# Expert tiles of a mixture-of-experts kernel: two result banks, 47 tiles instead of 48, a fused 256-wide product with a sum on VectorE, weight casts on GpSimd and copies on ScalarE

## The diff under test

- The second product of a tile goes into one of two banks in turn, and ScalarE copies every tile to SBUF; VectorE copies none. The stores use 3 buffers for 4.
- The number of tiles is 47, the bound of the sum of the rounded-up tile counts, where it was 48.
- The first product: high and low parts of the rows lie side by side, so that 4 products are 256 wide (high weights by both) and 4 are 128 wide (low weights by high rows). VectorE adds the two halves out of PSUM into SBUF, and both Gelus read SBUF, the second in place and behind the first.
- GpSimd casts the expert weights (high parts), with 3 buffers for 2. The gathers take their indices straight from `xrow`, so VectorE's small copies of them are gone.
- The loops of the stage are unrolled on all engines.
- The decay and bonus vectors come in 2 transfers instead of 8 and are transposed by TensorE into PSUM instead of by VectorE.

```diff
@@ -50,9 +50,10 @@
     HOLD = NCH - 14
     TAIL_QUADS = (2, 0, 1, 3)
     RING = 3
+    YB = 3
     BR = 96
     TPE = NTOK // P
-    SLOT_TILES = 2 * NTOK // P + E
+    SLOT_TILES = (2 * NTOK + E * (P - 1)) // P
     TROWS = E * TPE + SLOT_TILES
     EPS = 1e-5
     TH = T // 2
@@ -116,13 +117,13 @@
         w1_raw = sb("w1_raw", [P, RING, KC, P], where=ring_mem)
         ring_mem.close()
         routed_mem = ExitStack()
-        xghi = sb("xghi", [P, 2, KC, P], f32r, routed_mem)
-        xglo = sb("xglo", [P, 2, KC, P], f32r, routed_mem)
-        e1hi = sb("e1hi", [P, 2, KC, P], f32r, routed_mem)
-        e1lo = sb("e1lo", [P, 2, KC, P], f32r, routed_mem)
+        xgp = sb("xgp", [P, 2, KC, 2, P], f32r, routed_mem)
+        xghi, xglo = xgp[:, :, :, 0], xgp[:, :, :, 1]
+        e1hi = sb("e1hi", [P, 3, KC, P], f32r, routed_mem)
+        e1lo = sb("e1lo", [P, 3, KC, P], f32r, routed_mem)
         rf = sb("rf", [P, 2, P], where=routed_mem)
         rhi = sb("rhi", [P, 2, P], f32r, routed_mem)
-        ysb = sb("ysb", [P, 4, D], where=routed_mem)
+        ysb = sb("ysb", [P, YB, D], where=routed_mem)
         rlo = sb("rlo", [P, 2, P], f32r, routed_mem)
         routed_mem.close()
         sb("rings", [P, 9 * RING * D])
...
@@ -249,7 +249,7 @@
         CBT0, RANK0 = 128, 256
         t_bank = [misc, up[0]]
         r_bank = [up[1], up[2]]
-        y_bank = acc[0]
+        y_bank = [acc[0], acc[1]]
         x_in = [sem(f"x_in{q}") for q in range(NQ)]
...
@@ -492,13 +464,9 @@
             for c in (HOLD, HOLD + 1):
                 load_w2(c, c, c % CH)
-            def store_y(s, static):
-                sp.wait_ge(rye[static % 2], y_taken(s, static))
-                sp.dma_start(y_tiles[s], ysb[:, static % 4]).then_inc(yst[static % 4], 16)
-            with sp.Fori(0, SLOT_TILES // 4) as i:
-                for j in range(4):
-                    store_y(4 * i + j, j)
+            for s in range(SLOT_TILES):
+                sp.wait_ge(rye, s + 1)
+                sp.dma_start(y_tiles[s], ysb[:, s % YB]).then_inc(yst[s % YB], 16)
             for c in range(HOLD, NCH):
...
@@ -614,8 +582,13 @@
                     .then_inc(rank_ps, 1)
+            pe.wait_ge(pcon.sem, pcon.at(0, "id"))
+            pe.wait_ge(uw_in, 16 * 2)
+            nc.tensor.transpose(misc[:, 0:2 * CB], wu[:].rearrange("b g c -> b (g c)"),
+                                ident[0:2 * CB, 0:2 * CB]).then_inc(uw_ps, 1)
             pe.wait_ge(pcon.sem, pcon.at(0, "tri"))
             pe.wait_ge(c_in, 16 * 10)
+            pe.wait_ge(tab.sem, tab.at(0, "wu"))
             nc.tensor.transpose(misc[:, 0:CH], b1_rows[:], ident[0:CH, 0:CH]).then_inc(b1_ps, 1)
             pe.wait_ge(b1_ok, 1)
             for tb in range(TB):
@@ -672,71 +645,59 @@
                     pe.wait_ge(rt.sem, rt.at(TB * (q + 1) - 1, "rank"))
                     gate_product(q + 1)
-            def routed_T(s, static):
-                i = static % 2
-                pe.wait_ge(g_in[static % 4], 16 * ((s - static) // 4 + static // 4 + 1))
+            def routed_T(s):
+                i = s % 2
+                pe.wait_ge(g_in[s % 4], 16 * (s // 4 + 1))
                 need(pe, rxh, s - 1)
                 need(pe, rxl, s - 1)
                 for k in range(KC):
-                    last = nc.tensor.transpose(t_bank[i][:, P * k:P * k + P], xg[:, static % 4, P * k:P * k + P],
+                    last = nc.tensor.transpose(t_bank[i][:, P * k:P * k + P], xg[:, s % 4, P * k:P * k + P],
                                                ident[:])
                 last.then_inc(rT, 1)
-            def routed_up(s, static):
-                i = static % 2
+            def routed_up(s):
+                i = s % 2
                 pe.wait_ge(rxh, s + 1)
                 pe.wait_ge(rxl, s + 1)
                 pe.wait_ge(r1hi, s + 1)
                 pe.wait_ge(r1lo, s + 1)
-                need(pe, rhh, s - 1)
-                need(pe, rff, s - 1)
+                need(pe, rsm, s - 1)
                 for k in range(KC):
-                    last = splits(r_bank[i][:, 0:P], (e1hi[:, i, k], e1lo[:, i, k]), (xghi[:, i, k], xglo[:, i, k]),
-                                  k == 0, k == KC - 1)
+                    both = xgp[:, i, k].rearrange("p a n -> p (a n)")
+                    nc.tensor.matmul(r_bank[i][:, 0:2 * P], e1hi[:, s % 3, k], both, start=k == 0, stop=False)
+                for k in range(KC):
+                    last = nc.tensor.matmul(r_bank[i][:, 0:P], e1lo[:, s % 3, k], xghi[:, i, k], start=False,
+                                            stop=k == KC - 1)
                 last.then_inc(rup, 1)
-            def routed_down(s, static):
-                i = static % 2
-                e = pe.value_load(rvT[0:1, bass.ds(s, 1)], min_val=0, max_val=E - 1)
+            def routed_down(s):
+                i = s % 2
+                e = pe.value_load(rvT[0:1, s:s + 1], min_val=0, max_val=E - 1)
                 pe.wait_ge(rhh, s + 1)
                 pe.wait_ge(rhl, s + 1)
-                if not isinstance(s, int) or s:
-                    pe.wait_ge(rye[(static - 1) % 2], y_taken(s - 1, static - 1))
-                splits(y_bank[:], (rhi[:, i], rlo[:, i]), (e2hi[:, e], e2lo[:, e]), True, True).then_inc(ry, 1)
+                need(pe, rye, s - 1)
+                splits(y_bank[i][:], (rhi[:, i], rlo[:, i]), (e2hi[:, e], e2lo[:, e]), True, True).then_inc(ry, 1)
             pe.wait_ge(tvec.sem, tvec.at(0))
             pe.wait_ge(h_hi, HOLD)
             pe.wait_ge(h_full, HOLD)
-            routed_T(0, 0)
-            routed_T(1, 1)
-            routed_up(0, 0)
+            routed_T(0)
+            routed_T(1)
+            routed_up(0)
             pe.wait_ge(r2hi, E)
             pe.wait_ge(r2lo, E)
-            pe.wait_ge(acc_free, TB * (NQ - 1) + 1)
-            NL = SLOT_TILES // 4 - 1
-            for s in range(4):
-                routed_T(s + 2, s + 2)
-                routed_up(s + 1, s + 1)
-                routed_down(s, s)
-            with pe.Fori(1, NL) as it:
-                for j in range(4):
-                    s = 4 * it + j
-                    routed_T(s + 2, j + 2)
-                    routed_up(s + 1, j + 1)
-                    routed_down(s, j)
-            for s in range(4 * NL, SLOT_TILES):
+            pe.wait_ge(acc_free, TB * (NQ - 1) + len(y_bank))
+            for s in range(SLOT_TILES):
                 if s + 2 < SLOT_TILES:
-                    routed_T(s + 2, s + 2)
+                    routed_T(s + 2)
                 if s + 1 < SLOT_TILES:
-                    routed_up(s + 1, s + 1)
-                routed_down(s, s)
-            pe.wait_ge(rhh, SLOT_TILES)
-            pe.wait_ge(rff, SLOT_TILES)
-            pe.wait_ge(rye[0], SLOT_TILES // 2)
-            pe.wait_ge(rye[1], SLOT_TILES // 2)
+                    routed_up(s + 1)
+                routed_down(s)
+            pe.wait_ge(rsm, SLOT_TILES)
+            pe.wait_ge(rye, SLOT_TILES)
             up_product(HOLD, HOLD, NQ - 1)
             up_product(HOLD + 1, HOLD + 1, NQ - 1)
             last_chunks(step, until=NCH - 2)
@@ -850,10 +811,9 @@
                 nc.scalar.copy(cbT[:, tb], misc[0:BR, CBT0:CBT0 + P]).then_inc(cbt_ok, 1)
             nc.scalar.preload_act_table_set("natural_log_exp_and_others")
-            for g in range(GB):
-                act.dma_start(wu[32 * g:32 * g + CB], decay.rearrange("(b p) -> b p", p=32)).then_inc(uw_in, 16)
-                act.dma_start(wu[32 * g + CB:32 * g + 2 * CB], bonus.rearrange("(b p) -> b p", p=32))\
-                    .then_inc(uw_in, 16)
+            for at, vector in ((0, decay), (CB, bonus)):
+                act.dma_start(wu[at:at + CB], vector.rearrange("(b o p) -> b o p", o=1, p=32)
+                              .broadcast_to([CB, GB, 32])).then_inc(uw_in, 16)
             tables_first()
             wkv_exp(0)
             tables_late()
@@ -906,40 +866,44 @@
             act.wait_ge(w2_hi, HOLD)
             act.wait_ge(h_full, HOLD)
-            def routed_w1(s, static):
-                e = act.value_load(rvT[0:1, bass.ds(s, 1)], min_val=0, max_val=E - 1)
-                need(act, rup, s - 1)
-                nc.scalar.copy(e1hi[:, static % 2], ew1_sb[:, e]).then_inc(r1hi, 1)
-            def routed_x(s, static):
-                i = static % 2
+            def routed_x(s):
+                i = s % 2
                 act.wait_ge(rT, s + 1)
                 need(act, rup, s - 1)
                 nc.scalar.copy(xghi[:, i], t_bank[i][:].rearrange("p (k n) -> p k n", k=KC)).then_inc(rxh, 1)
-            def routed_h(s, static):
-                i = static % 2
-                b = bslot[:, bass.ds(s, 1)]
+            def routed_h(s):
+                i = s % 2
+                b = bslot[:, s:s + 1]
                 act.wait_ge(tvec.sem, tvec.at(0))
-                act.wait_ge(rup, s + 1)
+                act.wait_ge(rsm, s + 1)
                 need(act, ry, s - 1)
```

(143 more changed lines are left out.)

## The computation

```python
x = x + wkv(w, u, layernorm(x), ctx)          # 16 x 128 x 512
xf = layernorm(x).reshape(2048, 512)
gates = softmax(xf @ gate_w + gate_b)
topv, topi = jax.lax.top_k(gates, 2)
combine = jnp.sum(jax.nn.one_hot(topi, 16) * topv[..., None], axis=1)
h = gelu(jnp.einsum('nd,edh->neh', xf, ew1) + eb1)
eo = jnp.einsum('neh,ehd->ned', h, ew2) + eb2
routed = jnp.einsum('ned,ne->nd', eo, combine)
hs = gelu(jnp.einsum('nd,sdh->snh', xf, sw1) + sb1[:, None, :])
shared = jnp.einsum('snh,shd->nd', hs, sw2) + jnp.sum(sb2, axis=0)
x = x + (shared + routed)
```

## Baseline

| | us |
|---|---|
| median of 3 executions (968.39 to 969.45) | 969.3 |
| profiled execution, its time | 971.24 |
| profiled execution, its span | 969.6 |
| first transposes of the routed stage | start at 727.45 |
| first product of the shared experts behind the stage | starts at 884.57 |
| PE busy | 863.2 (89%) |
| DVE busy | 653.1 (67%) |
| ACT busy | 496.4 (51%) |
| POOL busy | 152.6 (16%) |
| between 760 and 880 us: PE, DVE, ACT, POOL busy per 10 us | about 8.4, 6.3, 6.6, 3.3 |

### Profiler output for the unedited kernel

How to read it: one execution, slowest core, us unless ns; L and a number is a source line. 1 busy time by engine, 2 the same in 40 slices (tenths; PEclk the granted TensorE clock), 3 DMA queues, 4 the chain that set the end, 5 groups by cost and what they waited for, 6 DMA issues and landing times.

```text
span 969.6 us, 15991 instructions
## 1 busy us (share of the span) xinstructions
PE 863.2 (89%) x4182; PEld 718.7 (74%) x4183; DVE 653.1 (67%) x1372; ACT 496.4 (51%) x877; POOL 152.6 (16%) x175
## 2 busy tenths in 40 slices
PE   0019999999999999999999999999998888888997
PEld 0017888887788888878888888788888777777886
DVE  5997868754677777656877765457655666664674
ACT  3516565543456563444565634435534666664441
POOL 1010000011200000211000011202222333332750
PEclk9999999999999999999999999999997999999999
DMA  7222333359553333863332255656852555556975
GB/s 177 55 84 79 109 99 97 92 90 182 95 153 105 97 95 100 165 134 110 109 109 88 88 100 128 183 153 132 191 158 91 171 173 168 167 163 223 294 224 182
DMA packets 121313, 131.09 MB, mean 135 GB/s; under 512 B 10006, under 2 KB 83798, under 8 KB 120748
## 3 DMA queue, kind: packets, MB, share of 16 engines
q1 hardware_dynamic: 112220, 105.06, 40.7%
q0 software_dynamic: 8784, 25.37, 8.8%
q10 hardware_dynamic: 256, 0.02, 0.0%
HBM read 107.17 MB, written 23.24 MB: 135 GB/s over the span
## 4 chain that ended last, share of the span: by engine, by line
PE 84%; DVE 5%; issue 3%; DMA 2%; ACT 1%; SPq 1%; ACTq 1%; POOL 0%; DVEq 0%; POOLq 0%
PE up L530 14%; PE up L531 14%; PE up L532 14%; PE acc L575 11%; PE acc L571 11%; PE acc L572 11%; PE acc L530 2%; DMA w_raw<-in_L_ffn_sw 2%; PE misc L681 1%; PE acc L532 1%; PE acc L531 1%; PE up L681 1%; ACTq L910 1%; DMA wu<-in_L_xattn_u 1%; SPq L419 1%
## 5 line engine op out<-in xcount | busy, mean ns | idle before, releaser
L530 PE MATMUL up<-xs,w1hi 128*128 128x512 f32 x512 | 203.7, 398 | 7.0 <-ACT xs L839 6.1
L532 PE MATMUL up<-xs,w1lo 128*128 128x512 f32 x512 | 200.2, 391 | 0.0
L531 PE MATMUL up<-xs,w1hi 128*128 128x512 f32 x512 | 199.9, 390 | 0.0
L571 PE MATMUL acc<-w2hi,hhi 128*128 128x512 f32 x504 | 196.1, 389 | 0.0
L572 PE MATMUL acc<-w2lo,hhi 128*128 128x512 f32 x504 | 196.1, 389 | 0.0
L777 ACT ACTIVATE hhi<-up,b_col 128x512 fp32r<-128x512 f32 x128 | 88.3, 690 | 169.1 <-PE up L532 143.3
L962 DVE TENSOR_TENSOR hlo<-hf,hhi 128x512 fp32r<-128x512 f32 x128 | 88.0, 687 | 105.7 <-ACT hf L780 66.1
L575 PE MATMUL acc<-w2hi,hlo 128*128 128x512 f32 x504 | 135.0, 390 | 0.0
L530 PEld LDWEIGHTS up<-xs,w1hi 128*128 128x128 f32 x512 | 96.5, 188 | 27.5 <-ACT xs L839 6.9
L532 PEld LDWEIGHTS up<-xs,w1lo 128*128 128x128 f32 x512 | 96.4, 188 | 20.9
L531 PEld LDWEIGHTS up<-xs,w1hi 128*128 128x128 f32 x512 | 96.7, 189 | 19.2
(11 more groups left out here) (232 smaller groups left out, 1220.4 us busy)
## 6 DMA issues: line engine op xcount, KB each, us to landing
w_raw<-in_L_ffn_sw SPq DMA_DIRECT2D x256, 256.0 KB
expert_rows<-ysb SPq DMA_DIRECT2D x48, 256.0 KB
X<-in_x SPq DMA_DIRECT2D x16, 256.0 KB, 4.8
vin<-in_ctx SPq DMA_DIRECT2D x16, 256.0 KB
xn_rows<-kn POOLq DMA_DIRECT2D x16, 256.0 KB, 7.8
e2raw<-in_L_ffn_ew SPq DMA_DIRECT2D x16, 256.0 KB, 5.4
ew_sb<-in_L_ffn_ew SPq DMA_DIRECT2D x16, 256.0 KB
out<-X SPq DMA_DIRECT2D x12, 256.0 KB, 4.5
```

The lines of the kernel that those rows point to most:

```text
L530: nc.tensor.matmul(o, lhs[0], rhs[0], start=start, stop=False)
L531: nc.tensor.matmul(o, lhs[0], rhs[1], start=False, stop=False)
L532: return nc.tensor.matmul(o, lhs[1], rhs[0], start=False, stop=stop)
L571: nc.tensor.matmul(acc[t][:], hh, w2hi[:, slot], start=first or again, stop=False)
```

## Expected

A chain through ScalarE and VectorE, about 2.5 us, with GpSimd close, bounds a routed tile, taken as 2.6 us. From 969.3 us, 25.5 for the stage and 4 for the start leave 939.8; predicted 939 us, 924 to 957.

## Measured

Run time went down by 3.1%.

The changed kernel takes 938.63 us (median of 4 executions, 936.74 to 940.99), the kernel before 969.25 (median of 4, 968.39 to 969.45): a ratio of 0.9687, interval 0.9659 to 0.9715. The profiled execution took 940.29 us with a span of 938.6.

What follows compares the result with a forecast made beforehand.

Steps and rivals of the forecast that it cites:

- TensorE waits for the copy out of the single bank: Routed stage before: TensorE waits for the result copy queued on VectorE or ScalarE, in tiles of 3.08 us; two banks remove it.
- A ring through two engines bounds the changed tile, 2.4 us, 2.5 with handovers: Routed tile: Gelus and next high part on ScalarE, low part and sum on VectorE; 2.4 us, about 2.5 with handovers.
- The sum of 256 columns: VectorE's sum ahead of the next Gelu in the routed stage, estimated at 0.42 us, between 0.29 and 0.68.
- I take 2.6 us a tile: Length of a routed tile, taken with GpSimd at 2.3 to 2.8 us close to the 2.5 us of ScalarE and VectorE.
- GpSimd's gather with its issue: GpSimd's gather for each routed tile: 1.17 us plus 0.25 of issue.
- the cast at 0.6 to 1.0: GpSimd's cast of 512 columns for each routed tile, 0.6 to 1.0 us, scaled from 0.29 us for 128.
- The 9.5 us for filling, draining and clock: Routed stage: filling, draining and the lower clock at the start took 9.5 us beyond 48 x 3.08 and keep it.
- The start gives 4 us: Kernel start: two transfers issued first land some 4 us sooner, VectorE's chain starts that much earlier, 4 us off the total.
- a stage term: Routed stage: 47 tiles make 122 us, the stage takes 132 us; 25.5 us off the total.
- The fused product shortens TensorE's part: Routed stage, first product: fusing it shortens TensorE's work in a tile; no separate size given.
- Casts leave ScalarE: Routed stage: index copies, bank copies and casts leave VectorE and ScalarE, listed as help; no separate size given.
- GpSimd, blocked by VectorE, could make it slower: Routed stage: gathers and casts blocked by VectorE's subtractions take 3.6 us a tile, stage 179, total 987; chance of slower 0.03.

Runs made afterwards that it cites:

- The start part alone: The kernel before with only the decay and bonus vectors loaded in two transfers and transposed by TensorE; 963.36 us (median of 9) for 969.19.

## Afterwards

### Why the prediction was right, and where two of its terms were off

**The main cause.** The routed stage became 30.4 us shorter, of 31.0 in all, and the largest part of it is that TensorE no longer waits for the copy out of a single result bank. The second bank alone, put into the kernel before, shortened the stage by 18.3 us, from 157.1 to 138.8, and the kernel to 0.982 of its time (0.974 to 0.990). Taken out of the changed kernel it cost 11.1 us of stage and about 10 us in all (ratio 0.979 for 0.969). The rest of the 30.4 us: unrolled loops 9.2 us alone and 4.0 beside the second bank; one tile fewer 2.6 (the time of a tile); what is left, 134.8 - 2.6 - 126.7 = 5.5 us, falls to all other parts together, the new orders of VectorE's and ScalarE's work with all copies on ScalarE and no index copies among them, and was not taken apart. These are lengths in single profiled executions. In that of the kernel before TensorE's granted clock stood at 0.52 for 12.5 us near the start of the stage, in most others at about 0.75, and some 3 us of each difference against it can be this; a steady tile (mean from the 11th to the 41st), free of it, went from 3.10 us to 2.76 with the second bank alone and to 2.51 with the whole change.

**"TensorE waits for the copy out of the single bank": right**, by the runs above. In the kernel before the profile put 18.9 us of TensorE's idle time in 39 tiles down to VectorE's copy, all of it on every other tile, and none to ScalarE's copies; with the second bank alone TensorE's busy share between 760 and 830 us rose from 84% to 96%.

**"A ring through two engines bounds the changed tile, 2.4 us, 2.5 with handovers": right.** A ring is a chain of steps whose last one releases the first of the next round. In the timeline of the changed kernel one high Gelu starts 2.51 us behind the other, and between them stand the plain Gelu, the high part, the low part and the sum. Turning one order on VectorE, the sum ahead of the low part, cut the ring: 2.39 us a tile for 2.57 in the mean over the stage, and a stage of 118.3 us for 126.7. The sum of 256 columns was estimated at 0.42 us and took 0.41.

**"I take 2.6 us a tile", for GpSimd: the step that was off.** GpSimd's gather with its issue was put at 1.42 us and measured 0.97 + 0.15; the cast at 0.6 to 1.0 and measured 0.61. That is 1.7 us a tile for the 2.3 to 2.8 forecast, and GpSimd idled 0.8 us a tile. The 1.17 us of the gather had been read from another one, of result rows behind the stage; the stage's own took 1.05 us in the kernel before (mean ns behind the busy time; the last column is its wait for VectorE's index copy):

```profile
L1570 POOL DMA_INDIRECT xg<-xn_rows,idx x35 | 36.7, 1048 | 72.7 <-DVE idx L1413 72.7
```

The added 0.1 us made 4.7 us over 47 tiles, and the stage was forecast at 132 us where it took 126.7. The 9.5 us for filling, draining and clock were nearly right: 157.1 - 48 x 3.08 is 9.3, and 126.7 - 47 x 2.51 = 8.7.

**"The start gives 4 us": off in this execution, and what covered the other error.** The vectors landed 5.7 us earlier and the first product started 5.2 us earlier, but the stage started 0.6 us later. About 1.6 us went at TensorE's first products, which ran 0.43 us apart for 0.23, and 4.8 us net near 235 us, where TensorE waited 3.9 us for a second weight and then had a granted clock of 0.66 for 5 us; 0.5 us came back later. The start part alone gave 5.8 us in the kernel before. Over eleven profiled executions, six with the new start and five with the old, 2.6 us of 5.8 reached the stage in the mean. So 939 us was hit by a stage term 5 us too small in its gain and a start term over 4 us too large, and that the two nearly cancelled was luck. Behind the stage another 1.2 us was gained that the forecast did not have.

**What the prediction listed as help and was none.** "The fused product shortens TensorE's part": it does, but the sum that it needs stands in the ring; with 12 products and no sum a tile took 2.58 us for 2.57 (2.48 for 2.51 in the steady part), and TensorE was busy all of the time. "Casts leave ScalarE": with the cast back on ScalarE a tile took 2.57 us as well, since it fits into ScalarE's wait for the sum. The unrolling was not in the prediction at all.

**"GpSimd, blocked by VectorE, could make it slower" did not come.** In the changed kernel the gather took 0.97 us in the median. Longer ones were seen in neighbours of it: 1.23 us in the median with the product unfused, and 1.47 with one bank, where it started just behind a subtraction of VectorE's:

```profile
798.50 0.69 DVE L1365 TENSOR_TENSOR e1lo<-ew_sb,e1hi 128x512 fp32r<-128x512 f32 x1
798.55 1.48 POOL L1542 DMA_INDIRECT xg<-xn_rows,xrow  x1 [0.15 <-issue]
```

Even there GpSimd had idle time left (0.52 us ahead of the next cast), so it did not bound a tile there.

### What to carry to other kernels

Before counting what a change takes off an engine, write down the ring of one round, through the queues' orders as well as through the data; work that is moved out of a place where its engine waits anyway gains nothing. A sum or copy that an engine can do now should stand in its order ahead of work that waits for another engine: that one order was worth 8.4 us of the stage here, where the fusion and the moved cast, each taken back, changed a tile by nothing. Where a total is hit, compare the terms: two of them were off here by about as much and in opposite directions. And where lengths of a stage are compared from single executions, look at the granted clock of each first.

### What the hardware did that was not expected

VectorE's subtraction of two SBUF operands (512 columns) took 1128 ns in the median in the changed kernel with its first product unfused, where GpSimd's cast, which reads SBUF too, started just ahead of it, and 692 ns in the changed kernel with the cast moved back to ScalarE:

```profile
L1364 DVE TENSOR_TENSOR e1lo<-ew_sb,e1hi x47: 674/1128/1134, 725.8 to 844.3; 128x512 fp32r<-128x512 f32 x47
```

```profile
L1374 DVE TENSOR_TENSOR e1lo<-ew_sb,e1hi x47: 680/692/694, 729.4 to 846.4; 128x512 fp32r<-128x512 f32 x47
```

```profile
797.13 0.61 POOL L1538 CAST e1hi<-ew_sb 128x512 fp32r x1 [0.49 <-PE up L500]
797.16 1.13 DVE L1364 TENSOR_TENSOR e1lo<-ew_sb,e1hi 128x512 fp32r<-128x512 f32 x1
```

Both start within 0.03 us of each other, and the subtraction ends 1.16 us behind the start of the cast: the cast's 0.61 us and most of the subtraction's 0.69 lie one after the other, 0.14 us short of the sum. It is close to what the Trainium skill's page "SBUF — State Buffer", section "SBUF: two separate sides", says: a VectorE operation with two SBUF inputs and a GpSimd operation that reads SBUF take a shared pair of ports in turn, the one that starts first for its whole length. In the changed kernel the same subtraction took 684 ns in the mean; in its timeline it starts when the cast has ended. The longer subtraction didn't set the length of a tile in the unfused kernel, where TensorE was busy all of the time.
